# The first attention's values in two halves of 256 queries, with two chunks of the maxima between them

## The diff under test

In `steps` the units are now walked in pairs. Both units' scores come first, then chunk, half of the values ("left": queries 0 to 255 of the quarter), chunk, chunk, the other half ("values": queries 256 to 511), chunk. Before it was scores, chunk, chunk, scores, chunk, values, chunk. In the pair with "out" this step now stands ahead of the second unit's chunks; in the pair with "turn" it stands after the first unit's two chunks and the left half. Each half is four matmuls of 256 columns instead of 512, with the same weights loaded for each half. Only the right half signals the end of the group.

```diff
-            for u in range(UNITS):
-                yield ("scores", u)
-                for place, (kind, dh, k) in enumerate(PLAN[u]):
-                    if place == len(PLAN[u]) // 2 and u % 2 == 1 and not (first and e == 0 and u < 2):
-                        yield ("values", u // 2 - 1)
+            def wanted(items):
+                for kind, dh, k in items:
                     if peeled and dh > 0 and e + dh >= NB:
                         continue
                     if first and e + dh < 0:
                         continue
                     yield (kind, e + dh, k)
+            for w in range(UNITS // 2):
+                yield ("scores", 2 * w)
+                yield ("scores", 2 * w + 1)
+                for n, part in ((2 * w, "left"), (2 * w + 1, "values")):
+                    chunks = [s for s in PLAN[n] if s[0] == "chunk"]
+                    others = [s for s in PLAN[n] if s[0] != "chunk"]
+                    yield from wanted(others[:1] if others and others[0][0] == "out" else [])
+                    yield from wanted(chunks[:1])
+                    if not (first and e == 0 and w == 0):
+                        yield (part, w - 1)
+                    yield from wanted(chunks[1:])
+                    yield from wanted(others if others and others[0][0] == "turn" else [])
             if last and e == NB - 1:
+                yield ("left", UNITS // 2 - 1)
                 yield ("values", UNITS // 2 - 1)
...
-                elif kind == "values":
+                elif kind in ("left", "values"):
                     quarter, quad = k // (TT // 4) % NCH, k % (TT // 4)
                     hv = e if k >= 0 else e - 1
+                    cols = slice(0, CH // 2) if kind == "left" else slice(CH // 2, CH)
...
                     for g in range(4):
-                        last = pe.matmul(PO[g * VW:(g + 1) * VW, :], V[hv % NB][:, quad * 4 + g, :],
-                                         E[:, (2 * k + g // 2) % PSLOTS, g % 2 * CH:(g % 2 + 1) * CH],
-                                         start=(quad == 0), stop=(quad == TT // 4 - 1))
-                    last.then_inc(av_quad, 1)
+                        last = pe.matmul(PO[g * VW:(g + 1) * VW, cols], V[hv % NB][:, quad * 4 + g, :],
+                                         E[:, (2 * k + g // 2) % PSLOTS, g % 2 * CH + cols.start:g % 2 * CH + cols.stop],
+                                         start=(quad == 0 and kind == "left"), stop=(quad == TT // 4 - 1 and kind == "values"))
+                    if kind == "values":
+                        last.then_inc(av_quad, 1)
```

More of the change, by code:

```diff
@@ L317, in schedule @@
                     out.append(("load", e + 3, 0))
-                out += [(s[0], e, s[1]) if s[0] in ("scores", "values") else s
+                out += [(s[0], e, s[1]) if s[0] in ("scores", "left", "values") else s
                         for s in steps(part == "first", part == "last", e, part == "last")]
```

## The computation

```python
q = _rope(proj(Wq, bq)); k = _rope(proj(Wk, bk)); v = proj(Wv, bv)   # (4, 16, 2048, 16)
scores = jnp.einsum('bhtd,bhsd->bhts', q, k) / scale
attn = jax.nn.softmax(scores, axis=-1)
out = jnp.einsum('bhts,bhsd->bhtd', attn, v)
...
x = _layernorm(x + _L0_attn_ref(x, ...), axis=-1)
x = _layernorm(x + _L0_ffn_ref(x, ...), axis=-1)
```

## Where the time went without the edit

| what | value |
|---|---|
| time, median of 3 runs (lowest, highest) | 7899.91 us (7882.01, 7949.84) |
| profiled execution: time, span | 7906.86 us, 7905.0 us |
| PE busy over the span | 7062.9 us (89%) |
| DVE busy over the span | 5069.3 us (64%) |
| ACT busy over the span | 3235.9 us (41%) |
| first attention, 2400 to 2800 us: PE, DVE, ACT busy | 376.88, 319.87, 258.94 us |
| first attention, 2400 to 2800 us: granted TensorE clock | 0.92 |
| first attention, 400 to 800 us: granted TensorE clock | 0.87 |

### One profiled run, no edit

How to read it: one execution, slowest core, us unless ns; L and a number is a source line. 1 busy time by engine, 2 the same in 40 slices (tenths; PEclk the granted TensorE clock), 3 DMA queues, 4 the chain that set the end, 5 groups by cost and what they waited for, 6 DMA issues and landing times. The chain is left out here.

```text
span 7905.0 us, 103385 instructions
## 1 busy us (share of the span) xinstructions
PE 7062.9 (89%) x31272; PEld 3345.0 (42%) x31272; DVE 5069.3 (64%) x8970; ACT 3235.9 (41%) x3980; POOL 1863.5 (24%) x1287
## 2 busy tenths in 40 slices
PE   8699999999999999999982768999999999999998
PEld 4344444444444444443541543444444444444444
DVE  5487777777878787776248335555555555556554
ACT  2166666666666666666120321222222222222222
POOL 5300000000000000000110552444444444444445
PEclk9688888888989998889576777888999999999988
DMA  5311111111111111110242442221222222222221
GB/s 206 140 34 39 31 37 39 36 33 39 39 36 35 36 39 38 33 36 11 87 137 44 86 104 76 55 54 52 56 71 63 55 59 73 55 55 76 55 55 33
DMA packets 292728, 462.81 MB, mean 59 GB/s; under 512 B 97058, under 2 KB 175460, under 8 KB 273284
## 3 DMA queue, kind: packets, MB, share of 16 engines
q1 hardware_dynamic: 277764, 437.35, 18.7%
q0 software_dynamic: 14464, 18.97, 1.4%
HBM read 260.60 MB, written 109.08 MB: 47 GB/s over the span
## 5 line engine op out<-in xcount | busy, mean ns | idle before, releaser
L491 DVE TENSOR_REDUCE b_mx<-b_pm 128x1 f32<-128x512 f32 x4096 | 2554.6, 683 | 608.1 <-PE b_pm L423 607.0
L467 ACT ACTIVATE b_e<-b_ps 128x1024 f32<-128x1024 f32 x2048 | 1998.3, 1022 | 1276.6 <-PE b_ps L413 1258.0
L423 PE MATMUL b_pm<-b_k,b_q 48*128 48x512 f32 x4096 | 1633.2, 492 | 126.3 <-DMA b_v<-scratch_vs 60.2
L423 PEld LDWEIGHTS b_pm<-b_k,b_q 48*128 48x128 f32 x4096 | 752.0, 205 | 1576.8 <-DVE b_mx L491 1322.3
L413 PE MATMUL b_ps<-b_q,b_k 50*128 50x512 f32 x4096 | 1338.7, 464 | 35.7 <-issue 25.3
L1677 DVE TENSOR_REDUCE d_mx<-d_pm 128x1 f32<-128x512 f32 (+3 forms) x1280 | 768.9, 607 | 851.7 <-PE d_pm L1551 545.0
L1617 ACT ACTIVATE d_e<-d_ps 128x1024 f32<-128x1024 f32 (+1 forms) x640 | 601.0, 939 | 1599.6 <-PE d_ps L1571 954.1
L441 PE MATMUL b_po<-b_e,b_v 128*32 128x512 f32 x8192 | 1240.0, 681 | 0.9 <-ACT b_e L467 0.6
L1501 POOL TENSOR_TENSOR d_esum<-d_esum,d_e 128x1024 f32<-128x1024 f32 (+1 forms) x384 | 804.8, 2096 | 887.5 <-ACT d_e L1617 879.9
L597 POOL MEMSET c_ones<- 1x128 f32 x1 | 0.2, 195 | 3447.6 <-POOLq L235 3447.6
L413 PEld LDWEIGHTS b_ps<-b_q,b_k 50*128 50x128 f32 x4096 | 680.1, 207 | 81.7 <-issue 34.3
(11 more groups left out here) (169 smaller groups left out, 6651.7 us busy)
## 6 DMA issues: line engine op xcount, KB each, us to landing
d_xc<-scratch_x1t SPq DMA_DIRECT2D x128, 512.0 KB, 4.2
b_q<-scratch_qs SPq DMA_DIRECT2D x128, 256.0 KB
b_k<-scratch_ks SPq DMA_DIRECT2D x128, 256.0 KB
d_qq<-d_h SPq DMA_DIRECT2D x256, 128.0 KB, 2.7
scratch_qs<-a_s SPq DMA_DIRECT2D x8, 2048.0 KB, 6.7
scratch_ks<-a_s SPq DMA_DIRECT2D x8, 2048.0 KB, 6.6
scratch_vs<-a_v SPq DMA_DIRECT2D x4, 4096.0 KB, 17.6
b_q<-scratch_qs SPq DMA_DIRECT2D x128, 128.0 KB
```

The lines of the kernel that those rows point to most:

```text
L423: pe.matmul(pm[:, :], Q[e % NB][rows, t * P:(t + 1) * P], K[e % NB][rows, c * CH:(c + 1) * CH], start=True, stop=True).then_inc(ring_ready, 1)
L467: nc.scalar.activation(E[:, k % PSLOTS, :], PS[k % 2][:, :], ACT.Exp, scale=HD ** -0.5).then_inc(e_ready, 1)
L491: nc.vector.reduce_max(MX[:, t, c:c + 1], pm[:, :], AX.X).then_inc(ring_read, 1)
```

## A guess before measuring

The prediction took VectorE and TensorE to share the limit in the first attention, TensorE alone at the lower clock level. It summed 7900 - 85 + 40 - 25 to about 7830 us, range 7690 to 7980.

## Measured

The edit cost 5.6% of the run time.

The changed kernel takes 8350.27 us (median of four runs, 8279.34 to 8374.36), the kernel before in the same comparison 7890.96 us: a ratio of 1.0559, 95% interval 1.0466 to 1.0652. The change makes the kernel 5.6% slower. The ratios here are taken over the runs in the fast state and are not the quotients of the medians.

The account below looks back on a forecast made before the run.

Parts of the forecast that it names:

- the time at the lower level: First attention, lower clock level: extra handover and fixed part cost about 0.25 us in 160 rounds, plus 40 us.
- the gain at the upper level: First attention, upper clock level: chunks between halves feed VectorE, about 0.1 us less in some 840 rounds, minus 85 us.
- the turn at a head's end: Scores and half the values fill TensorE's wait for negated maxima; 0.4 us net for each of 64 heads, minus 25 us.
- The named way to the slower side: First attention: handover and weight loads cost 0.35 us, TensorE's round becomes 2.8 us; about 8000 us; slower by over 1%: 0.23.

## Looking back

### Why the prediction was wrong

The main cause of the measured outcome: cutting the values into two equal parts with chunks of the maxima between them makes the TensorE clock, once it has fallen, stay at its lower level about three times as long. The mean lower spell (an unbroken stretch at 1.2 GHz) grew from 7.6 to 24.2 us, the time at that level in the first attention from 731 to 2137 us, and the kernel from 7891 to 8350 us. (A round is four score matmuls, four chunks of the maxima and one group of values.)

- **The step that failed: the time at the lower level was taken as given.** The prediction read from the profile that about a fifth of the first attention runs at the lower level, counted some 160 rounds there, and priced only what each of them would cost more (0.25 us, in all 40 us). The price was no worse than that, 0.16 us (4.16 to 4.32 us a round). The number was not constant: 731 us in rounds of 4.16 us are about 176 rounds, 2137 us in rounds of 4.32 us about 495. An estimate from these figures: 1406 us more at the lower level, in rounds of 4.32 us that would take about 2.5 at the upper one, lose 1406 x (1 - 2.5 / 4.32), about 590 us. With the small price and less the two gains below, this leaves about 400 us of the 450 that the first attention lost; the rest is not assigned.
- **It is the cut with chunks between, not the new order and not the smaller matmuls.** With the new order and the values whole the kernel took 7852.9 us, ratio 0.9925; with the two halves side by side in the old place, no chunk between them, 7880.49 us, ratio 0.9991; with the halves apart and the scores where they were before 8441.75 us, ratio 1.0648.
- **It is not the round's length.** With the left part of the values cut to 32 or 128 columns instead of 256, a round at the lower level takes 4.32 us all the same, but the spells last 10.4 and 17.2 us and the ratios are 1.0054 and 1.0151. With the values whole, four tiny fp32 matmuls between two chunks, and so a second change from chunks to fp32 matmuls and back in each round, give part of the effect (spells 13.4 us, ratio 1.0268); the same extra matmuls right behind the values give none (7.2 us, ratio 1.0021). That the place of the cut matters is shown, with the smaller part on the left or two equal ones; how the chip comes to it is not.
- **Right, and undersized: the gain at the upper level.** The prediction had chunks between the halves feed VectorE and summed TensorE's new round to 2.57 to 2.65 us. Rounds came down from 2.70 to 2.49 us. In one of them the parts are 0.93, 0.57, 0.43 and 0.56 us: the halves and the two chunks took what was counted, and the chunk with the four scores and the next chunk 0.93 us instead of 1.0. VectorE's idle time fell from 0.22 to 0.02 us a round (median of rounds 8 to 12 of a head at the upper level), so both engines are nearly full. VectorE's floor is a little lower than the 2.48 us taken for it: in the kernel before, three reductions in a row take 1.88 us and four 2.48, so each further one adds 0.60, and four in a steady run 2.40. At 0.21 us in the 758 rounds that lay wholly at the upper level before, this would have been worth about 160 us, had the clock stayed.
- **Right, and undersized: the turn at a head's end.** The wait for the negated maxima fell from 1.07 to 0.20 us on average, and the wait for the returned maxima ahead of the next head's scores, which was to take half of it back, did not grow (0.53 to 0.46 us): 60 us less idle time over 64 heads, where 25 were counted. What this was worth by itself no run shows.
- **The named way to the slower side was another one.** The prediction named one way to a slower kernel: TensorE's upper round grows to 2.8 us by the doubled handover, and the time ends at about 8000 us. The upper round became shorter, and the loss came from a change of level that stood in no term of the sum.

With the changed rounds only in rounds 8 to 13 of a head's 16, counted from 0, where the clock was at its upper level in all 64 heads, and the old rounds everywhere else, the mean spell came back to 9.2 us and the ratio to 1.0102 (7962.63 us). The changed rounds saved 65 us. The three rounds around the turn then cost 98 us more, at a lower clock; why stays open.

The Trainium skill, page "TensorE: Matmul & The Clock Gate", section "A second HAM failure mode: psum-queue depth-cycling", tells of a kernel whose clock swings between its two levels because TensorE stands for moments between groups of matmuls. Here too the clock swings between two levels (95 falls before, 87 after), but more idle time is not what came with the longer spells in the trace: between 400 and 3600 us PE counts as busy in 3172.47 us after the change and in 3039.28 before it, at a granted clock of 0.71 and 0.89. The ends of matmuls are modelled in the profile, so idle moments too short to show are not excluded.

### What to carry to other kernels

Where a stage lives at both clock levels, the share of time at the lower one can be an outcome of how the work is cut and placed and not a constant (731 and 2137 us here): ask of a change whether its rounds lift the clock as soon after the places where it falls, and read that from the windows behind such a place. Interleaving short pieces to keep another engine fed can shorten the round at the upper level (2.70 to 2.49 us here) and still lose, if the new round lifts the clock later (24.2 us instead of 7.6). The count of falls (95 and 87), the length of the spells and the round at each level, taken separately, show which of the three has moved.

### What the runs showed of the hardware that was not expected

- PE busy did not tell the clock's level: in the longest lower spell after the change (75.1 us) PE shows one idle moment, 1.27 us long, and is busy without a gap in the 67 us behind it, at a granted clock of 0.50.
- The same steps in the same order, with only the place of the cut in the values moved (32, 128 and 256 of 512 columns on the left), gave lower spells of 10.4, 17.2 and 24.2 us at an equal round of 4.32 us.
- Dividing an fp32 values step of 512 columns into two of 256 side by side, with twice the weight loads, cost at most 0.01 us in the round: 4.16 us at the lower level, where PE shows no idle time, in both.
